# A first stage with more PSUM banks for its closing transposes, split copy signals and another order of copies

### What is the reference?

```python
h = conv1d(x, weight, padding=4) + bias            # (8, 750, 128)
xn = layernorm(h)
q, k, v = xn @ Wq + bq, xn @ Wk + bk, xn @ Wv + bv
scores = where(causal, q @ k.T, -inf)
y = xn + softmax(scores) @ v
h = h + layernorm(y) * gamma + beta
x2 = layernorm(h)                                  # the second normalization, input of the experts
logits = x2 @ Wr                                   # 8 columns
```

### Which lines change?

The transposes of the second normalization go to three banks (7, 1 and 3) instead of one, and the second half of the logits to bank 3 instead of bank 6. The copy of the turned probabilities signals its first part (tiles 0 to 3) and its last part (tiles 4 and 5) by separate semaphores. The tensor engine turns the probabilities of tile 5 before it transposes the first pair of xn, and the scalar engine copies in that order. The scalar engine also moves the second and third pair of x2 together, ahead of the second half of q and k. The waits follow the new banks.

```diff
--- before.py
+++ after.py
@@ -234,7 +234,7 @@
         max_done = sem("max_done")
         probs_ready = sem("probs_ready")
         probsT_done = sem("probsT_done")
-        probsT_ready = sem("probsT_ready")
+        probsT_ready, probsT_last_ready = sem("probsT_ready"), sem("probsT_last_ready")
         pv_done = sem("pv_done")
         y_ready = sem("y_ready")
         ve2_done, rs2_done = sem("ve2_done"), sem("rs2_done")
@@ -253,6 +253,9 @@
 
         def make_bank(n):
             return {1: ps_close, 4: ps[:, 0, :], 5: ps[:, 3, :], 7: ps[:, 2, :]}.get(n, ps_make)
+
+        def close_bank(n):
+            return {1: ps[:, 1, :], 2: ps[:, 3, :], 4: ps[:, 3, :]}.get(n, ps_close)
 
         def xn_tile(b, i):
             return xn[:, bass.ds(b % 2, 1), i, :].rearrange("p a d -> p (a d)")
@@ -319,7 +322,7 @@
 
 
                 bank = make_bank(n)
-                if n < 2:
+                if n == 1:
                     wait(pe, close_read, CLOSES * (b - 2))
                 wait(pe, make_read, MAKES * b + (0, 0, 1, 3, 3, 3, 6, 6)[n])
                 if n < 3:
@@ -343,19 +346,25 @@
             def close(b, n):
 
 
-                wait(pe, close_read, CLOSES * b + min(n, 3))
+                if n == 0:
+                    wait(pe, close_read, CLOSES * b)
+                if n == 1:
+                    wait(pe, y_ready, min(TILES * (b + 2) - 1, TILES * BATCH))
+                if n >= 3:
+                    pe.wait_ge(close_read, CLOSES * b + 3)
                 if n < 3:
                     pe.wait_ge(x2_ready, PAIRS * b + n + 1)
                     for i in (2 * n, 2 * n + 1):
-                        mm = pe.transpose(ps_close[:, 128 * (i % 2):128 * (i % 2) + TILE], x2[:, i, :], T.ident[0:TILE, 0:TILE])
+                        mm = pe.transpose(close_bank(n)[:, 128 * (i % 2):128 * (i % 2) + TILE], x2[:, i, :], T.ident[0:TILE, 0:TILE])
                 else:
                     h = n - 3
-                    mm = pe.matmul((ps_close, ps_make)[h][:, 0:HALF], w_r[:], x2T[:, h * HALF:(h + 1) * HALF], start=True, stop=True)
+                    mm = pe.matmul(close_bank(n)[:, 0:HALF], w_r[:], x2T[:, h * HALF:(h + 1) * HALF], start=True, stop=True)
                 mm.then_inc(close_done, 1)
 
             def project_v(b):
 
                 wait(pe, probsT_ready, TILES * b)
+                wait(pe, probsT_last_ready, 2 * b)
                 wait(pe, y_ready, TILES * b)
                 for i in range(TILES):
                     mm = pe.matmul(ps_v[:, i // 3, D * (i % 3):D * (i % 3) + D], xnT[:, i * TILE:(i + 1) * TILE], w_v[:],
@@ -383,6 +392,8 @@
                     pe.wait_ge(v_ready, b + 1)
                 pe.wait_ge(probs_ready, n + 1)
                 wait(pe, probsT_ready, n)
+                if i == 5:
+                    pe.wait_ge(probsT_last_ready, 2 * b + 1)
                 for j in range(min(4, i + 1)):
                     mm = pe.transpose(ps_probsT[:, j, 0:TILE], probs[:, i % 2, j, :], T.ident[0:TILE, 0:TILE])
                 if i == 4:
@@ -399,6 +410,8 @@
                 if i != 4:
                     wait(pe, y_ready, n - (i == 5))
                 for j in range(i + 1):
+                    if j == 4:
+                        pe.wait_ge(probsT_last_ready, 2 * b + i - 3)
                     mm = pe.matmul(ps_out[i], probsT[:, j, :],
                                    v[:, bass.ds(b % 2, 1), j, :].rearrange("p a d -> p (a d)"),
                                    start=(j == 0), stop=(j == i))
@@ -413,10 +426,10 @@
                         values(b, i - 1)
                     if has_make and i < 3:
                         make(b + 1, i)
+                    if has_attend:
+                        turn_probs(b, i)
                     if has_make and i == 5:
                         make(b + 1, 3)
-                    if has_attend:
-                        turn_probs(b, i)
                 if not has_attend and has_make:
                     pe.wait_ge(weights_loaded, 16 * LOADS)
                 if has_make:
@@ -470,39 +483,46 @@
 
             def step(b, has_make, has_attend, has_close):
                 for i in range(TILES):
-                    if has_make and i == 5:
-                        move_pair(make_done, MAKES * (b + 1) + 4, xnT, ps_make, 0, make_read)
                     if has_attend:
                         act.wait_ge(probsT_done, TILES * b + i + 1)
                         m = min(4, i + 1)
-                        copy = act.copy(probsT[:, 0:m, :], ps_probsT[:, 0:m, 0:TILE])
+                        act.copy(probsT[:, 0:m, :], ps_probsT[:, 0:m, 0:TILE]).then_inc(probsT_ready, 1)
                         if i >= 4:
-                            copy = act.copy(probsT[:, 4:i + 1, :], ps_probsT_last[:, 0:i - 3, 0:TILE])
-                        copy.then_inc(probsT_ready, 1)
+                            act.copy(probsT[:, 4:i + 1, :], ps_probsT_last[:, 0:i - 3, 0:TILE]).then_inc(probsT_last_ready, 1)
                     if has_attend and i < TILES - 1:
                         exp(b, i + 1)
                     if has_make and i == 4:
                         wait(act, y_ready, TILES * b)
                         norm(b + 1, lambda t: xn_tile(b + 1, t), rs1, shift1, rs1_done, xn_ready)
-                for n in (4, 5):
-                    if has_make:
+                def move_x2(n):
+                    move_pair(close_done, CLOSES * (b - 1) + n + 1, x2T, close_bank(n), n, close_read)
+
+                def move_qk(h):
+                    n, columns = 6 + h, slice(h * HALF, (h + 1) * HALF)
+                    act.wait_ge(make_done, MAKES * (b + 1) + n + 1)
+                    act.activation(qT[0:D_ATT, columns], make_bank(n)[0:D_ATT, 0:HALF], ACT.Identity, bias=b_qk[0:D_ATT, 0:1])
+                    act.activation(kT[0:D_ATT, columns], make_bank(n)[D_ATT:, 0:HALF], ACT.Identity, bias=b_qk[D_ATT:, 0:1])\
+                        .then_inc(make_read, 1)
+
+                if has_make:
+                    for n in (3, 4, 5):
                         move_pair(make_done, MAKES * (b + 1) + n + 1, xnT, make_bank(n), n - 3, make_read)
-                for n in (6, 7, 8):
-                    if has_close:
-                        move_pair(close_done, CLOSES * (b - 1) + n - 5, x2T, ps_close, n - 6, close_read)
-                    if has_make and n < 8:
-                        columns = slice((n - 6) * HALF, (n - 5) * HALF)
-                        act.wait_ge(make_done, MAKES * (b + 1) + n + 1)
-                        act.activation(qT[0:D_ATT, columns], make_bank(n)[0:D_ATT, 0:HALF], ACT.Identity, bias=b_qk[0:D_ATT, 0:1])
-                        act.activation(kT[0:D_ATT, columns], make_bank(n)[D_ATT:, 0:HALF], ACT.Identity, bias=b_qk[D_ATT:, 0:1])\
-                            .then_inc(make_read, 1)
+                if has_close:
+                    move_x2(0)
+                if has_make:
+                    move_qk(0)
+                if has_close:
+                    move_x2(1)
+                    move_x2(2)
+                if has_make:
+                    move_qk(1)
                 if has_make:
                     exp(b + 1, 0)
                 if has_close:
                     wait(act, logits_stored, 16 * (b - 1))
                     for h in range(2):
                         act.wait_ge(close_done, CLOSES * (b - 1) + 4 + h)
-                        act.copy(logits[:, h, :], (ps_close, ps_make)[h][0:8, 0:HALF]).then_inc(close_read, 1)
+                        act.copy(logits[:, h, :], close_bank(3 + h)[0:8, 0:HALF]).then_inc(close_read, 1)
                     act.wait_ge(close_read, CLOSES * b)
                     act.dma_start(logits_rows[:, bass.ds(SEQ * (b - 1), SEQ)],
                                   logits[:].rearrange("e a t -> e (a t)")).then_inc(logits_stored, 16)
```

### What does the profiler show before the change?

The page is one execution under the profiler, slowest core; times in us unless marked ns, Lnnn a source line. Parts: engine busy times, 40 slices in busy tenths (PEclk is TensorE's granted clock), DMA queues, the critical chain, the costliest instruction groups (busy, mean ns, idle before and its releaser), DMA issues. The chain is left out here.

```text
span 1025.6 us, 28453 instructions
## 1 busy us (share of the span) xinstructions
PE 800.0 (78%) x10491; PEld 599.0 (58%) x10492; DVE 536.7 (52%) x2145; ACT 532.6 (52%) x1002; POOL 446.4 (44%) x442
## 2 busy tenths in 40 slices
PE   3989988885103897777623799999999999299996
PEld 3777777763001565545412467677677675189995
DVE  1476666676487454343105236666566553455553
ACT  1454454553000332222202699999999999156663
POOL 2112122222101788888862223664673655434443
PEclk9999999998555899898966799999999999689998
DMA  2281111111302243443332563364354361133331
GB/s 57 55 224 47 47 47 32 47 32 42 34 2 57 44 89 66 66 66 66 43 31 91 149 154 101 94 136 118 87 137 116 87 144 36 37 91 89 89 92 33
DMA packets 73174, 78.93 MB, mean 77 GB/s; under 512 B 19611, under 2 KB 61467, under 8 KB 73059
## 3 DMA queue, kind: packets, MB, share of 16 engines
q1 hardware_dynamic: 53251, 58.03, 22.5%
q0 software_dynamic: 19136, 17.96, 9.5%
q10 hardware_dynamic: 672, 1.34, 0.6%
HBM read 46.89 MB, written 30.83 MB: 76 GB/s over the span
## 5 line engine op out<-in xcount | busy, mean ns | idle before, releaser
L1434 ACT ACTIVATE d_weights<-d_ps 125x750 f32<-125x750 f32 x384 | 284.6, 794 | 31.9 <-PE d_ps L1269 21.4
L1269 PE MATMUL d_ps<-d_qs,d_ks 96*32 96x375 bf16 (+1 forms) x3072 | 195.6, 327 | 12.9 <-DMA d_qs<-split_q 12.1
L1361 PE MATMUL d_ps<-d_weights,d_v_wide 125*32 125x188 f32 (+2 forms) x2944 | 190.3, 330 | 0.6 <-issue 0.4
L1361 PEld LDWEIGHTS d_ps<-d_weights,d_v_wide 125*32 125x32 f32 x2944 | 93.4, 110 | 32.2 <-issue 1.5
L977 POOL DMA_INDIRECT residual_rows<-c_ys,c_ids_out x64 | 101.5, 1586 | 23.7 <-issue 20.7
L538 POOL TENSOR_TENSOR rs<-ve,minus_half 125x6 f32<-125x6 f32 x24 | 31.9, 1328 | 182.1 <-DVE ve L584 182.1
L1269 PEld LDWEIGHTS d_ps<-d_qs,d_ks 96*32 96x32 bf16 (+1 forms) x3072 | 75.4, 96 | 58.7 <-issue 20.0
L1503 POOL DMA_INDIRECT moe_rows<-d_rows,d_place x48 | 59.0, 1229 | 112.0 <-DVE d_place L1668 82.3
L966 POOL DMA_INDIRECT c_xs<-x_rows,c_ids x64 | 63.9, 999 | 80.6 <-DVE c_ids L1074 64.7
L1052 ACT ACTIVATE c_hT<-c_ps,c_b 128x512 f32<-128x512 f32 x64 | 44.0, 687 | 93.4 <-PE c_ps L1015 93.0
L1916 POOL DMA_INDIRECT out<-e_out,e_token x54 | 52.4, 971 | 74.8 <-DVE e_out L2019 74.5
(11 more groups left out here) (276 smaller groups left out, 1552.6 us busy)
## 6 DMA issues: line engine op xcount, KB each, us to landing
e_rows<-moe_rows SPq DMA_DIRECT2D x54, 128.5 KB, 2.1
split_k<-d_parts SPq DMA_DIRECT2D x8, 562.5 KB, 4.4
d_ks<-split_k SPq DMA_DIRECT2D x16, 281.2 KB
d_qs<-split_q SPq DMA_DIRECT2D x15, 281.2 KB
c_w<-L_ffn_W SPq DMA_DIRECT2D x16, 256.0 KB, 3.2
split_q<-d_parts SPq DMA_DIRECT2D x7, 562.5 KB, 3.6
xpad<-x SPq DMA_DIRECT2D x16, 187.5 KB, 3.2
x_rows<-x SPq DMA_DIRECT2D x8, 375.0 KB
```

What stands on the lines that cost most here:

```text
L1269: mm = pe.matmul(out[c:end], lhsT[:, c:end], rhs, tile_position=(0, c), **flags)
L1361: mm = pe.matmul(ps_ao[half][32 * j:32 * j + 32, columns], v_wide[:, i, GROUP_HEADS * g + j, :], weights[:, s % WEIGHT_RING, j, columns], ...
L1434: act.activation(weights[:, s % WEIGHT_RING, 2 * u:2 * u + 2, :], ps_scores[u], ACT.Sigmoid, scale=HEAD_D ** -0.5)\
```

### How long did it take before?

| | |
|---|---|
| time, median of 3 runs | 1030.24 us (1028.18 to 1031.73) |
| the profiled execution | 1027.46 us, span 1025.6 us |
| TensorE busy in the whole span | 800.0 us (78%) |
| TensorE, VectorE, ScalarE busy in the 30 us from 110 | 26.93, 20.10, 14.65 us |
| one full step, from one first convolution to the next (113.22 to 141.32 us) | 28.10 us |

### What did the forecast say?

TensorE was taken to set the pace in the changed stage, so only its waits could be won: 6.3 + 1.8 + 3.5 = 11.6 us, less 1.5 us allowance. 1030.2 - 10.1 gave about 1020 us, 8 times in 10 between 1016 and 1026.

### What happened to the run time?

Change in run time: -1.1%.

The kernel after takes 1017.30 us (median of 4 runs, 1017.23 to 1019.60), beside 1029.21 us for the kernel before in the same comparison (4 runs, 1027.63 to 1031.73). The ratio is 0.9887 with a 95% interval of 0.9861 to 0.9914, that is 8.9 to 14.3 us less.

What follows compares the result with a forecast made beforehand.

Steps and rivals of the forecast that it cites:

- The direction: Whole kernel: faster with chance 0.88, within 0.3% with 0.09, slower with 0.03.
- the bottleneck: In the changed stage TensorE sets the pace, busy 26.93 of 30 us, against VectorE 20.10 and ScalarE 14.65 us.
- the three waits: TensorE's waits for the shared x2 transpose bank (6.3 us), the logits copy (1.8 us) and the turned probabilities' last copy (11.1 us).
- The idle time of some 3.1 us: TensorE's idle time in one batch of about 28.1 us of the changed stage; only its waits can be won.
- The transposes of the second normalization (x2): Pair transposes share one bank, the third waiting for the second's copy; three banks remove all of it, minus 6.3 us.
- The wait of the next convolution for the logits copy: Convolution waits for the logits copy out of its bank in five batches; moving the second half elsewhere gives minus 1.8 us.
- The split copy and the turned order: Values product of tile 5 starts 0.5 us earlier, near 132.57, over seven batches: minus 3.5 us.
- tile 4's gain: What tile 4 wins at the values product's 0.83 us copy wait is waited away again behind the normalization.
- The allowance of 1.5 us for small new waits: 1.5 us taken off the gain for new waits at points where ScalarE has more queued.
- The slower case: Clock near 0.93 instead of 1.00 on some 200 us of matmuls costs 15 us, kernel near 1035 us; slower: chance 0.03.

### Why was the prediction right, and where its terms were off?

**The main cause.** TensorE set the pace of the first stage (busy for 26.93 us of 30), and the change took waits for PSUM banks and copies out of its program. One step fell from 28.10 to 26.00 us, the stage by 13.03 us. Added to the kernel before one at a time, three banks for the x2 transposes with the new copy order took 6.03 us off the stage, a bank of its own for the second half of the logits 2.89 us, and the split signal with tile 5 turned first 4.11 us. The sum is 13.03 us, what the whole change gave, so the parts don't interact.

**The forecast was 1020 us, from 1016 to 1026; 1017.30 us was measured.** The sum was 11.6 us less 1.5 us of allowance, so 10.1 us; the stage gave 13.03. The direction, the bottleneck and the three waits were right. The sizes of the terms were not: the time lies inside the range, 2.7 us under the forecast, and the stage alone gave 2.9 us more than the 10.1. The idle time of some 3.1 us that the forecast gave for a batch of 28.1 us is that of the window of 30 us; in proportion a batch had 2.9 us. The sum doesn't use it.

**The transposes of the second normalization (x2), forecast 6.3 us, measured 6.03 us, nearly right by luck: two errors cancelled.** The forecast added up all ten waits that the profile lists. Six of them, in the full steps, were worth 0.99 us each and not the 0.74 us that is shown. These are the places in the kernel before:

```profile
135.60 0.80 PE L340 MATMUL ps<-xnT,w_qk 128*128 128x375 f32 x2
137.14 0.43 PE L350 MATMUL ps<-ident,x 125*128 125x125 f32 x2 [0.74 <-ACT x2T L453]
...
140.74 0.22 PE L377 MATMUL ps<-causal,ident 125*125 125x125 bf16 x1
141.32 2.45 PE L331 MATMUL ps<-w_conv,xpad 128*125 128x128 f32 x20 [0.37 <-ACT logits L505]
```

From the product of q and k to the start of the transposes behind it took 1.54 us before (135.60 to 137.14) and 0.64 us after (129.55 to 130.19): 0.90 us less, where the row shows 0.74. The other four waits, in the last two steps, were worth under 0.1 us together. The last step shows it best. This is the timeline of the kernel before:

```profile
249.95 1.63 DVE L644 TENSOR_SCALAR x<-resid,mv,rs 125x128 f32<-125x128 f32 x6 [1.44 <-POOL rs L538]
250.70 0.65 PE L350 MATMUL ps<-ident,x 125*128 125x125 f32 x2 [5.36 <-DVE x L644]
...
251.90 2.27 SPq L298 DMA_DIRECT2D residual_rows<-resid  x1
...
254.09 2.87 PE L353 MATMUL ps<-x2T,w_r 128*128 128x375 f32 x4 [0.46 <-ACT x2T L453]
...
262.24 0.35 SPq L745 DMA_DIRECT2D p_tokens<-logits_rows  x1
```

and this the kernel after:

```profile
236.20 1.63 DVE L664 TENSOR_SCALAR x<-resid,mv,rs 125x128 f32<-125x128 f32 x6 [1.44 <-POOL rs L558]
...
236.95 1.62 PE L358 MATMUL ps<-ident,x 125*128 125x125 f32 x6 [6.60 <-DVE x L664]
...
238.15 2.24 SPq L301 DMA_DIRECT2D residual_rows<-resid  x1
...
239.02 2.87 PE L361 MATMUL ps<-x2T,w_r 128*128 128x375 f32 x4 [0.46 <-ACT x2T L466]
...
248.46 0.35 SPq L765 DMA_DIRECT2D p_tokens<-logits_rows  x1
```

From the x2 transposes to the logits product it took 3.39 us before and 2.07 us after, 1.32 us less. From the normalization (249.95 and 236.20) to the load that begins the next stage it took 12.29 and 12.26 us. What starts with the normalization and doesn't change is the store of x2 and of the residual: the residual's took 10.3 us from its issue to the next stage's load in both. The waits of SyncE in the kernel before name it too:

```profile
SPq L313 <- DMA residual_rows<-resid: 7.6, 1, 7.6
```

Line 313 is the last of the three waits for stores that end the stage; the kernel after has the same 7.6 us. So 1.32 us won on the way to the logits changed nothing at the stage's end. No run moved the store itself.

**The wait of the next convolution for the logits copy, forecast 1.8 us, measured 2.89 us.** Of the three waits this is the one that was sized most wrongly. The idle row was 0.37 us, five times; with the second half of the logits in another bank alone each step fell by 0.57 us. The row counts idle time from the modelled end of the last matmul. Before the change the last matmul started at 140.74, the convolution at 141.32, 0.58 us later. With the whole change the two starts are 133.73 and 133.79, 0.06 us apart, and with the logits bank alone they are 0.06 us apart too (140.06 and 140.12). The difference is 0.52 us: without the wait the next matmul starts 0.16 us before the end of the last. The convolution block itself took 2.40 us instead of 2.45, which is the rest. The Trainium skill, "TensorE: Matmul & The Clock Gate", section "What happens when you issue a matmul", says that a matmul's drain overlaps the fill of the next one. The starts 0.06 us apart behind a matmul of 0.22 us agree with it.

**The split copy and the turned order, forecast 3.5 us, measured 4.11 us.** The values product of tile 5 was to start 0.5 us earlier in seven batches; it gave 0.52 us a step. The forecast put its start 2.94 us behind that of the normalization (132.57 - 129.63), and with the whole change it was 2.92 us (127.07 - 124.15). The eighth step, which has no normalization to hide behind, gave 0.44 us and was left out of the sum. That tile 4's gain is waited away behind the normalization was right: with the split signal alone the full step fell by only 0.27 us, with the turned order alone by 0.27 us, and the step without a normalization by 0.44 us with the split and by nothing with the order.

**The allowance of 1.5 us for small new waits was wrong.** No new wait on the path appeared; the xn transposes wait 11.2 us for the normalization in all, where it was 10.6, and as they do so with the split signal and the turned order alone too, that is inside the 4.11 us. ScalarE's copy order is what prevents a new one: with the three banks but the old order a step fell by 0.52 instead of 0.99 us, as the logits product waited 0.55 us for the last x2T copy behind q and k.

**The slower case, that the denser stage makes the granted clock fall to about 0.93, did not come.** TensorE was busy for 28.61 of 30 us, and from 30 to 230 us of the span its granted clock stayed at 1.00. It was 0.61 only from 230 to 250 us, where TensorE had little to do (4.84 us busy of 20). The kernel before had such a stretch too, 0.74 from 235 to 264 us with 12.08 us busy of 29.

**What the whole time shows of it.** The profiled executions differ by 10.2 us, 2.8 us less than the stage gave, the medians by 11.9 us (8.9 to 14.3). The stages behind the first one, which the change doesn't touch, took 760.9 us in the profile of before and 764.4 us in that of after, and the first convolution of step 0 began 0.7 us earlier after. In six profiles of other variants the stages behind took 761.6 to 765.4 us, so two of the eight profiles are near 761 and six near 765. The kernel before alone varied from 1028.49 to 1033.46 us in 14 executions. So the 3.5 us between 760.9 and 764.4 are most likely a variation between executions and not an effect of the change; with one profile of each kernel that is not shown. The first convolution of step 0 began at 31.1 to 33.5 us in the eight profiles.

### What carries over to other kernels?

When one engine sets the pace, price a wait by comparing the distance between two starts with and without it, not by its idle row alone: for TensorE the row showed 0.37 us and the wait cost 0.57 us. Count a wait only in the steps where it lies on the path: the transposes of the second normalization gained 0.99 us in each full step and next to nothing in the last two. When a bank is given to one engine so that it needn't wait, look at the order of the copies on the other one too, as without it half of the gain (0.47 of 0.99 us a step) was lost in a later wait.

### What did the runs show of the hardware?

In the kernel after ScalarE copies the x2 transposes out of banks 1 and 3 (0.64 us from 130.71 for both) while TensorE writes v to banks 4 and 5 (1.48 us from 130.40), and the durations did not move: an x2T copy took 0.37 us before and after, a q or k copy 0.57 us. The Trainium skill, "PSUM — Partial Sum Buffer", section "PSUM bank collisions raise a hardware error", asks that accesses of two engines be kept apart by bank and quadrant with semaphores. The kernel's read counts are there for that; no run here shows what happens where two engines meet in one bank.

The stages behind the first one are the same code in all eight kernels and took 760.9 to 765.4 us in one profile of each, a spread of 4.5 us, while the full steps of the first stage lay within 0.12 us of each other in one execution. For a change of a few microseconds the step in the trace was the sharper measure: two parts that took 1.9 and 2.8 us off the stage could not be seen in single times of the whole kernel.
